# Attention in a recurrent block: the last key tile of each head group moves into the next group's first steps, and the maxima are spread over 28 steps

**Profiler page.** One profiled execution on the slowest core, in us unless ns is written; L12 is line 12 of the kernel. 1 busy time (PEld: TensorE's weight loads), 2 busy tenths in 40 slices (PEclk: granted clock), 3 DMA queues, 4 the chain that ended last, 5 costly groups with the idle time before them and its releaser, 6 DMA issues.

```text
span 1944.9 us, 23262 instructions
## 1 busy us (share of the span) xinstructions
PE 1321.2 (68%) x7288; PEld 577.9 (30%) x7288; DVE 1413.1 (73%) x1847; ACT 894.1 (46%) x900; POOL 837.9 (43%) x368
## 2 busy tenths in 40 slices
PE   5567999999999699999744372744727447274433
PEld 3233333333334467777210120201202012020101
DVE  6586777877761523233168989899899998989997
ACT  2204555555556222323446373563735637255342
POOL 5300000000000100000078787887878878788975
PEclk9798999999999789999776585866858567585756
DMA  5550110110000000000062512435133341323420
GB/s 174 118 84 19 32 26 9 29 32 1 1 1 1 24 11 22 16 20 10 25 235 100 205 68 107 151 111 194 68 128 147 116 173 68 140 116 120 167 76 11
DMA packets 56562, 153.47 MB, mean 79 GB/s; under 512 B 8806, under 2 KB 16535, under 8 KB 56199
## 3 DMA queue, kind: packets, MB, share of 16 engines
q1 hardware_dynamic: 56506, 152.80, 23.9%
HBM read 127.80 MB, written 24.77 MB: 78 GB/s over the span
## 4 chain that ended last, share of the span: by engine, by line
DVE 17%; PE 12%; ACT 9%; issue 9%; POOL 4%; DMA 1%; DVEq 0%; SPq 0%; ACTq 0%; POOLq 0%
DVE m_decay L1408 10%; PE m_aside L1079 6%; DVE early L1408 3%; DVE m_prod L1430 2%; ACT m_decay L1275 2%; POOL xn L1329 2%; PE m_aside L1106 1%; PE m_aside L1097 1%; PE m_aside L1114 1%; POOL early L1329 1%; ACT L1275 1%; PE m_y L1137 1%; PE m_y L1147 1%; POOL m_prod L1339 1%; PE m_aside L1087 1%
## 5 line engine op out<-in xcount | busy, mean ns | idle before, releaser
L1329 POOL TENSOR_TENSOR xn<-m_du_rep,m_b_rep 128x1024 f32<-128x1024 f32 x171 | 421.8, 2482 | 396.2 <-DMA m_du_rep<-du_scr 332.6
L1147 PE MATMUL m_y<-m_prod,m_ysel 128*32 128x512 f32 x1024 | 204.2, 940 | 388.2 <-DVE m_prod L1430 388.2
L1275 ACT ACTIVATE m_decay<-m_delta_rep,m_neg_a 128x1024 f32<-128x1024 f32 x256 | 284.9, 1116 | 367.9 <-DVE m_prod L1430 328.0
L521 ACT ACTIVATE c_probs<-c_pst 128x1024 f32<-128x1024 f32 x256 | 261.6, 1023 | 187.6 <-PE c_pst L443 187.5
L1408 DVE TENSOR_TENSOR_SCAN m_decay<-m_decay,xn 128x1024 f32<-128x1024 f32 x128 | 292.7, 2287 | 20.7 <-ACT m_decay L1275 18.5
L1430 DVE TENSOR_TENSOR m_prod<-m_decay,m_c_rep 128x1024 f32<-128x1024 f32 x192 | 234.6, 1222 | 29.0 <-PE m_y L1147 12.0
L539 DVE CUSTOM_DVE_ANT_0 c_junk<-c_pmax,c_window 128x512 bf16<-128x512 f32 x256 | 175.9, 691 | 104.7 <-PE c_pmax L416 97.1
L416 PE MATMUL c_pmax<-c_kpack,c_qpack 114*128 (+1 forms) x512 | 201.8, 400 | 54.3 <-DMA c_qpack<-c_neg_rows 18.1
L1329 POOL TENSOR_TENSOR early<-m_du_rep,m_b_rep 128x1024 f32<-128x1024 f32 x85 | 211.4, 2487 | 36.7 <-DVE m_decay L1408 28.8
L403 POOL COPY c_v_cur<-v_all 128x256 f32 x8 | 3.2, 400 | 480.7 <-PE c_po L463 480.7
L1147 PEld LDWEIGHTS m_y<-m_prod,m_ysel 128*32 128x32 f32 x1024 | 35.7, 147 | 549.7 <-DVE m_prod L1430 427.0
(11 more groups left out here) (164 smaller groups left out, 1617.1 us busy)
## 6 DMA issues: line engine op xcount, KB each, us to landing
m_delta_rep<-delta_scr SPq DMA_DIRECT2D x64, 512.0 KB, 7.3
m_du_rep<-du_scr SPq DMA_DIRECT2D x64, 512.0 KB, 7.9
m_b_rep<-bc_scr SPq DMA_DIRECT2D x32, 512.0 KB, 3.9
m_c_rep<-bc_scr SPq DMA_DIRECT2D x32, 512.0 KB, 4.8
delta_scr<-m_delta SPq DMA_DIRECT2D x16, 512.0 KB, 2.6
du_scr<-m_soft SPq DMA_DIRECT2D x16, 512.0 KB, 3.0
c_qpack<-parts_scr SPq DMA_DIRECT2D x72, 64.0 KB
c_kpack<-parts_scr SPq DMA_DIRECT2D x72, 64.0 KB
```

The source lines that it names most:

```text
L521: act.activation(probs[:, j % 8, :], pst[:, j % 2, :], ACT.Exp).then_inc(s["exp_done"], 1)
L1147: mm = pe.matmul(y[D_PER * j:D_PER * (j + 1), cut(n)], ysel[:, :], prod[:, (QUADS * Q + j) % RING_P, cut(n)], start=False, stop=True, skip ...
L1275: act.activation(decay[:, U % 2, :], delta_rep[:, r, :], ACT.Exp, scale=neg_a[:, K // BATCH % 2, p:p + 1]).then_inc(s["exp_done"], 1)
L1329: pool.tensor_tensor(drive[U % 3], du_rep[:, r, :], b_rep[:, sg, :], ALU.mult).then_inc(s["drive_done"], 1)
```

**Starting point.**

| what | value |
|---|---|
| median of three runs | 1931.95 us (1929.34 to 1944.32) |
| profiled execution, its own time / its span | 1946.65 us / 1944.9 us |
| TensorE, VectorE, ScalarE busy over the span | 1321.2, 1413.1, 894.1 us |
| stretch 420 to 480 us (attention): TensorE, VectorE, ScalarE busy of 60 us | 56.56, 43.95, 34.69 us |
| granted TensorE clock in that stretch | 0.97 |
| exponential of one step (L521), 256 in all | 1023 ns |
| copy of a group's sums (L523): first and last of the 8 begin at | 215.5 and 624.4 us |

**Task.**

```python
B, N, C = 2, 1024, 128; H, D = 16, 8
q = q * cos + _rotate_half(q) * sin        # the same for k
attn = jnp.einsum('bhqd,bhkd->bhqk', q, k) * SCALE
alibi = jnp.where(diff > 0, 0.0, diff) * slopes[:, None, None] * MAX_BIAS
w = jax.nn.softmax(attn + alibi, axis=-1)
out = jnp.einsum('bhqk,bhkd->bhqd', w, v)  # then the output projection
```

**Patch.** In a group that has a predecessor, steps 0 to 3 now call `weigh` for the last key tile of the group before; only the last group keeps its own four calls at its end. The turn of the next group's maxima stands in step 30, behind that step's scores, and the maxima are spread over 28 steps. ScalarE copies the previous group's sums at step 4 of the next group, before that step's exponential. The first group is written out ahead of the loop on TensorE and on ScalarE.

```diff
-        LEAD = 30
+        LEAD = 28
...
-        def second_pass(pe, g, with_next):
+        def second_pass(pe, g, with_next, after=True):
...
                 max_tiles(pe, g + 1, n0 + 1, n1, False)
+                if with_next and j == 30:
+                    turn_max(pe, g + 1)
                 if j >= 4:
                     weigh(pe, g, j // 4 - 1, j % 4)
-            if with_next:
-                turn_max(pe, g + 1)
-            for i in range(4):
-                weigh(pe, g, QT - 1, i)
+                elif after:
+                    weigh(pe, g - 1, QT - 1, j)
...
-            with pe.Fori(0, GROUPS - 1) as g:
+            second_pass(pe, 0, True, after=False)
+            with pe.Fori(1, GROUPS - 1) as g:
                 second_pass(pe, g, True)
             second_pass(pe, GROUPS - 1, False)
+            for i in range(4):
+                weigh(pe, GROUPS - 1, QT - 1, i)
...
-            with act.Fori(0, GROUPS) as g:
+            def copy_sums(g):
+                act.activation(o_all[:, bass.ds(g, 1), :].rearrange("p o q -> p (o q)"), po[:, :], ACT.Copy).then_inc(s["o_copied"], 1)
+
+            def exponentials(g, after):
                 for j in range(32):
                     kt = j // 4
+                    if j % 4 == 0 and (after or kt >= 2):
+
+                        act.wait_ge(s["pv_done"], g * QT + kt)
+                        if kt == 1:
+                            copy_sums(g - 1)
                     act.wait_ge(s["scores_ready"], g * 32 + (j + 1))
-                    if j % 4 == 0:
-                        if kt >= 2:
-                            act.wait_ge(s["pv_done"], g * QT + kt)
                     act.activation(probs[:, j % 8, :], pst[:, j % 2, :], ACT.Exp).then_inc(s["exp_done"], 1)
-                act.wait_ge(s["pv_done"], (g + 1) * QT + 1)
-                act.activation(o_all[:, bass.ds(g, 1), :].rearrange("p o q -> p (o q)"), po[:, :], ACT.Copy).then_inc(s["o_copied"], 1)
+
+            exponentials(0, False)
+            with act.Fori(1, GROUPS) as g:
+                exponentials(g, True)
+            act.wait_ge(s["pv_done"], GROUPS * QT + 1)
+            copy_sums(GROUPS - 1)
```

**Predicted.** TensorE was taken to bound the attention; the boundary terms summed to 0.0 us and the spread to 6 to 10 us over seven groups, 6 us taken: 1938 us, range 1925 to 1949 us.

**After the run.** The edit hardly moved the run time (+0.50%).

The change makes the kernel slower by half a per cent: the ratio of after to before is 1.0050, with a 95% interval of 1.0033 to 1.0067, which is 6 to 13 us. The medians of 22 runs each are 1940.66 us after and 1934.31 us before, 6.35 us or 0.33% apart, at the lower end of that interval. The profiled execution of after has a span of 1941.6 us, 3.3 us less than the profiled one of before; single executions scatter by more than the change is worth, so the profiles are compared over the attention alone.

A forecast was written before the change was run, and what follows sets the result against it.

The forecast's parts named there:

- The spread: Row maxima over 28 steps: four more three-tile steps a group, up to 1.5 us, perhaps 0.9; 6 us taken over seven.
- a boundary between groups that comes out even: At each of seven boundaries between groups: -2.3 + 0.6 + 1.2 + 0.5 = 0.0 us.
- The chain of the stores: Turn of maxima to next group's first tile: 4.49 us stays; idle time grows from 1.94 to about 2.5 us.
- The last weighing: At the boundary, 1.93 us and a 0.36 us wait removed (2.3 us); steps 0 to 3 get 1.2 us back.
- The copy of the sums: At step 4 of a group the weighing waits for this copy on ScalarE: an estimated 0.5 us.
- The strongest way to the other side: At boundaries: added work fits TensorE's waits, clock no longer dips; 1.5 us each gained, about 1921 us; no separate chance given.

**Why the prediction was right, and where its terms were off.**

The prediction was 1938 us, some 6 us slower than before, all of it from the spread, with a boundary between groups that comes out even. The measured ratio is 1.0050 (6 to 13 us by its interval), medians 6.35 us apart. The side was right, and the size at the lower edge of what was measured. That the sum came so near is partly luck: the spread cost about twice the forecast, a gain by the earlier turn was booked to another cause, the last group was left out, and these errors offset each other. The experiments build the change up part by part and show what the sum is made of:

| kernel | ratio to before | this part |
|---|---|---|
| maxima over 28 steps | 1.0062 (1.0040 to 1.0084) | +0.62% |
| and their turn in step 30 | 1.0001 (0.9977 to 1.0026) | -0.61% |
| and the last weighing in the next group's first steps (the whole change) | 1.0050 (1.0033 to 1.0067) | +0.49% |

By these intervals each difference is known to about 0.3%.

The main cause of the outcome is that two parts cost time and only one gains it. The spread and the earlier turn of the maxima cancel; the last weighing, put where TensorE is the limit instead of where it waits, is what is left, 2.0 us of waits for the copy of the sums included. With the weighing put back to the end of its group, and with it the copy of the sums and the plain loop over the groups, the kernel took the time of before (ratio 1.0001).

**The spread (forecast: four more steps that hold three of the row-maximum tiles instead of two, 0.9 to 1.5 us a group, 6 us taken in all).** Right in mechanism, sized low. With the spread alone the kernel was 0.62% slower, near 12 us, and at equal clock 1.64 us a group by the trace. TensorE's waits for VectorE ahead of the tiles grew from 5.7 us in 25 waits to 16.3 us in 69 with the spread alone, and to 13.9 us in 57 under the whole change. The reason is finer than "VectorE is slow". With a quarter of VectorE's work on the maxima taken out of the plain row maximum, the waits stayed at 13.9 us and the time at ratio 1.0052. With the same taken out of the windowed row maximum, those 57 waits were gone and the kernel was 0.7% below the whole change (ratio to before 0.9979). In each of the eight three-tile steps of a group the first tile is a windowed one, and the third tile takes its buffer: it waits for that one operation of 692 ns.

**The chain of the stores (forecast: 4.49 us from the turn of the maxima on TensorE, through their copy and three stores, to the next group, unchanged; idle time from 1.94 to about 2.5 us).** Right: 4.47 us and 2.40 us. With the turn one step earlier the chain lasted 4.43 us, the idle time fell to 1.09 us, and the kernel became 0.8% faster than the whole change. Now and then it is longer: at one boundary of before it took 5.46 us, as the issue of the stores took 2.87 instead of 1.89 us. The Trainium skill, "DMA: Bandwidth & Descriptors", section "Anatomy of one DMA — SWDGE (gpsimd) path", states a fixed cost of about 2.0 us for a DMA, mostly the confirmation of the write; it says so of another issuing path. In after the last of the three stores is issued by 333.61 us (a row of 1.87 us from 331.74 us), and the next group begins 1.76 us later, so the trace is near it.

**The last weighing (forecast: 2.3 us taken from the boundary, 1.2 us put back in steps 0 to 3).** The sum came out near even, but this step reads the boundary the wrong way round. The 1.93 us of weighing lay inside the time of the chain, where TensorE would have waited anyway. So taking it away from there gained nothing: what shortened the boundary by 2.13 us is the earlier turn. From the scores of a group's last step to the next group's first tile TensorE took 5.76 us before, 3.75 us after, and 3.76 us with the turn in step 30 and the weighing left at the end, where it had no idle time between the groups. Moved into steps 0 to 3, the weighing costs its own time: with it there they take 7.79 us, without it 5.25 us. Of these 2.54 us, 1.39 us were only moved (with the weighing at the end, the exponentials begin that much later, behind the copy of the sums and the load of a table); the other 1.15 us are lost, near the 1.2 us of the forecast.

**The copy of the sums (forecast: a wait of 0.5 us at step 4).** Measured 0.19 us in the inner groups and 0.84 us in the last, 2.0 us in all seven: too high, and small.

**The last group was left out of the sum.** It has no tiles, so before its first four exponentials followed each other at once: steps 0 to 3 took 3.78 us. With four weighings, a begin at low clock and the wait for the copy, steps 0 to 4 take 8.32 us instead of 5.27 us: 3.05 us, as much as six inner groups lose together (6 x 0.48 = 2.9 us). Some 1.0 us of it is the clock: with the turn one step earlier, where the last group began at full clock, these steps took 7.30 us.

**The strongest way to the other side (TensorE's clock no longer dips behind the boundary, 1.5 us a boundary gained).** It half came about: the granted clock over the attention (150 to 640 us) was 0.99 after and 0.97 before, with a stretch at the lower clock behind two of the seven boundaries instead of five. It could not carry the sum: in after one such stretch cost about 1.3 us (0.71 us in the gap between the exponentials and 0.58 us in steps 0 to 3), so three fewer are an estimated 4 us, and after is slower even so. The dips differ between boundaries of one execution and between executions, and the kernel with the spread alone shows 1.00 in groups 1 to 6 with the same idle time as before, so what decides them stays open.

**What to carry to other kernels.**

In this kernel, work that lay in the time of a fixed chain of copies and stores cost nothing there; before moving such work, see what ends the wait behind it, and start that chain earlier instead. A step that takes one tile more than its share was paced here by the time in which one buffer comes back, so read which operation the wait names: the average load of the engine does not tell. Here two parts that were each about 0.6% cancelled, which a single run of the whole change can't show. The two gains together, the turn one step earlier and the last weighing left at the end of its group, were not tried.

**What the runs showed of the hardware that was not expected.**

Behind the boundary's idle time of 1.9 to 2.4 us TensorE sometimes runs at the lower of its two clock levels (1.2 instead of 2.4 GHz) for some steps: a pair of score matmuls took 1.06 us instead of 0.60 us. With 1.09 us of idle time, the turn being one step earlier, no window of groups 1 to 6 of that execution shows a dip (granted clock 1.00 in all). But neither did the kernel with the spread alone, with 1.9 us of idle time, so no length of the idle time is shown to decide it.

Before, ScalarE loaded a table in seven of the eight groups (1283 ns each, 9.0 us in all) between the copy of the sums and the next exponential. After, the copy stands between two exponentials of the same loop body and there is no such load; the only one left is ahead of the first exponential of the attention, which both kernels have. First before, then after:

```profile
338.10 1.02 ACT L523 ACTIVATE o_all<-c_po 128x1024 f32 x1 [2.15 <-PE c_po L463]
339.14 1.28 ACT L521 ACT_TABLE_LOAD   x1
340.99 1.02 ACT L521 ACTIVATE c_probs<-c_pst 128x1024 f32<-128x1024 f32 x1 [0.57 <-PE c_pst L443]
```

```profile
343.23 1.02 ACT L518 ACTIVATE o_all<-c_po 128x1024 f32 x1 [0.56 <-PE c_po L463]
344.15 1.02 ACT L529 ACTIVATE c_probs<-c_pst 128x1024 f32<-128x1024 f32 x1
```

Before, the load is off the path at this boundary: the exponential behind it still waits 0.57 us for TensorE. The Trainium skill, "ScalarE: Activation LUTs", section "What ACT_TABLE_LOAD costs", gives about 1283 ns for a load, which the trace has to the nanosecond; the section "Table sets: the hidden batching unit" says that cheap functions such as the copy are in every set, and the kernel after bears that out. So it was the boundary of the loop body that called for the load, not the copy; that is inferred from these kernels, and no run here takes the copy away alone.
